# Layer 2 of a two-layer kernel: the 1024-wide product transposed, the unrounded quantisation left out, the low parts on VectorE

## The edit

The matrix products of the hidden rows are turned round: the weight is now the stationary side, so the hidden values come out with the 1024 features on the partitions and the tokens along the row, which is the form that the second product needs; nothing of them is transposed afterwards. Scaling to the absolute maximum, clipping and scaling back is left out, in both products. The rows are normalised before the first product, and mean and mean square of the hidden rows come out of TensorE: the mean from a column of ones beside the second weight, from which its column means are taken once (`column_sums`, `centre_weights`), and the mean square from squares that VectorE folds to 256 columns and TensorE sums (`square_sums`). All low parts are made on VectorE. The loop has NP rounds in place of NP + 2: all work of a pair up to its output lies in its own round, and the Newton steps stand alone. The router's load is issued behind the first load of `x`, and the last pair is finished on VectorE. Parts of the diff, cut where "..." stands:

```diff
+        hidT = [W[:, 2048 * i:2048 * i + 2048] for i in range(2)]
+        wpj2 = W[:, 4096:4096 + FF1 // P * ZW // 2].bitcast(F16).rearrange("p (c n) -> p c n", n=ZW)
+        sq = W[:, 5152:7200]
+        attT = W[:, 7200:7200 + GT * D].rearrange("p (s k n) -> p s k n", s=2, k=KH)
+        hiT = [A[:, 1024 * i:1024 * i + 1024].bitcast(F16) for i in range(2)]
+        loT = [A[:, 2048 + 1024 * i:3072 + 1024 * i].bitcast(F16) for i in range(2)]
...
-            def low(n):
-                pool.wait_ge(hi_ready, n + 1)
-                pool.tensor_tensor(lo16[n % GT], hid[n // GT % 2][:, n % GT, :], hi16[n % GT], ALU.subtract)\
-                    .then_inc(lo_ready, 1)
-
-            def finish(n):
-
-                q_, t = n % GT, n // GT + NP * (n % GT)
-                pool.wait_ge(zu_ready, n + 1)
-                pool.wait_ge(s1_ready, n // GT + 1)
-                then(pool.tensor_tensor(zu[:, q_, :], zu[:, q_, :], s1[n // GT % 2][:, q_, :], ALU.mult))
-                pool.tensor_tensor(x[:, t, :], x[:, t, :], zu[:, q_, :], ALU.add).then_inc(out_ready, 1)
+            def finish(p):
+
+                pool.wait_ge(zu_ready, GT * p + GT)
+                pool.wait_ge(s1_ready, p + 1)
+                then(pool.tensor_tensor(zu, zu, s1[p % 2], ALU.mult))
+                pool.tensor_tensor(pair(x, p), pair(x, p), zu, ALU.add).then_inc(out_ready, 1)
...
-            for p in range(NP + 2):
+            for p in range(NP):
+                attend(p)
                 if p + 4 < NP:
                     total(p + 4)
-                if p < NP:
-                    attend(p)
-                if p >= 2:
-                    for q_ in range(GT):
-                        finish(GT * (p - 2) + q_)
                 if p + 3 < NP:
                     add_gated(p + 3)
                 if p + 1 < NP:
                     score_products(p + 1)
-                if p < NP:
-                    for q_ in range(GT):
-                        low(GT * p + q_)
+                if p < LAST:
+                    finish(p)
...
-            def gelu(n):
-                q_ = n % GT
-                sc.wait_ge(scale_ready, 2 * (n // GT) + 2)
+            def gelu(p, j):
+
+                n = 4 * p + j
                 sc.wait_ge(fc_ps, n + 1)
-                if n >= 2 * GT:
-                    sc.wait_ge(lo_ready, n - 2 * GT + 1)
-                sc.activation(hid[n // GT % 2][:, q_, :], two[1][:, :], ACT.Gelu, scale=fcscale[n // GT % 2][:, q_:q_ + 1],
-                              accum_out=hsum[:, q_:q_ + 1]).then_inc(gelu_ready, 1)
-
-            def square(n):
-                q_ = n % GT
-                sc.wait_ge(nmean_ready, n // GT + 1)
-                sc.activation(sq[q_], hid[n // GT % 2][:, q_, :], ACT.Square, bias=nmean[:, q_:q_ + 1], scale=1.0,
-                              accum_out=ssq[:, q_:q_ + 1]).then_inc(sq_ready, 1)
-
-            def take_hT(n):
-                sc.wait_ge(hT1_ps, n + 1)
-                if n >= 2:
-                    sc.wait_ge(z_ps, n - 1)
-                sc.activation(hiT[n % 2], bk_(4).bitcast(F16), ACT.Copy).then_inc(hT1_ready, 1)
-                sc.activation(loT[n % 2], bk_(5).bitcast(F16), ACT.Copy).then_inc(hT1_ready, 1)
-
-            def high_hidden(n):
-
-                sc.wait_ge(clip_ready, n + 1)
-                if n >= GT:
-                    sc.wait_ge(hT1_ps, n - GT + 1)
-                sc.activation(hi16[n % GT], hid[n // GT % 2][:, n % GT, :], ACT.Copy).then_inc(hi_ready, 1)
+                if p >= 2 and j % 2 == 0:
+                    sc.wait_ge(lo_ready, 2 * (p - 2) + j // 2 + 1)
+                sc.activation(hidT[p % 2][:, 512 * j:512 * j + 512], bk_(2 + n % 3), ACT.Gelu, scale=gwv[:, 0:1])\
+                    .then_inc(gelu_ready, 1)
+
+            def square(p, h):
+
+                sc.wait_ge(gelu_ready, 4 * p + 2 * h + 2)
+                if p:
+                    sc.wait_ge(sqsum_ready, p)
+                sc.activation(sq[:, HALF * h:HALF * h + HALF], hidT[p % 2][:, HALF * h:HALF * h + HALF], ACT.Square)\
+                    .then_inc(sq_ready, 1)
+
+            def high(p, h):
+
+                sc.wait_ge(gelu_ready, 4 * p + 2 * h + 2)
+                if p >= 2:
+                    sc.wait_ge(z_ps, p - 1)
+                sc.activation(hiT[p % 2][:, HALF * h:HALF * h + HALF], hidT[p % 2][:, HALF * h:HALF * h + HALF], ACT.Copy)\
+                    .then_inc(hi_ready, 1)
...
             def gate2(p):
-                sc.wait_ge(z_ps, GT * p + GT)
+                sc.wait_ge(zhalf_ready, p + 1)
+                if p:
+                    sc.wait_ge(zu_ready, GT * p)
                 for q_ in range(GT):
-                    sc.activation(tz[:, q_, :], bk_(7)[:, D * q_:D * q_ + D], ACT.Tanh, scale=zhalf[p % 2][:, q_:q_ + 1])\
+                    sc.activation(tz[:, q_, :], z_bank(q_)[:, 0:D], ACT.Tanh, scale=zhalf[p % 2][:, q_:q_ + 1])\
                         .then_inc(ztanh_ready, 1)
 
-
-            gate(0)
-            gate(1)
-            gate(2)
-            high_q(0)
+            for p in range(3):
+                gate(p)
+            high_x(0)
             take_qkv(0)
-            gelu(0)
-            high_q(1)
-            gelu(1)
-            for q_ in range(GT):
-                square(q_)
-            for p in range(NP + 2):
-                if p < NP:
-                    own_value(p)
-                    half_tanh(p)
-                if 1 <= p <= NP:
-                    take_s1(p - 1)
-                if p >= 2:
-                    gate2(p - 2)
+            gelu(0, 0)
+            gelu(0, 1)
+            high(0, 0)
+            gelu(0, 2)
+            gelu(0, 3)
+            for p in range(NP):
+                own_value(p)
+                half_tanh(p)
+                high(p, 1)
+                for h_ in range(2):
+                    square(p, h_)
+                if p + 1 < NP:
+                    high_x(p + 1)
+                if p + 3 < NP:
+                    gate(p + 3)
+                take_attT(p)
                 if p + 1 < NP:
                     take_qkv(p + 1)
-                if p + 3 < NP:
-                    gate(p + 3)
+                gate2(p)
+                take_s1(p)
                 if p + 1 < NP:
-                    gelu(GT * (p + 1))
-                if 1 <= p <= NP:
-                    take_hT(GT * (p - 1))
-                if p + 1 < NP:
-                    gelu(GT * (p + 1) + 1)
-                if p + 2 < NP:
-                    high_q(p + 2)
-                if p < NP:
-                    take_attT(p)
-                if 1 <= p <= NP:
-                    take_hT(GT * (p - 1) + 1)
-                if p < NP:
-                    for q_ in range(GT):
-                        if p + 1 < NP:
-                            square(GT * (p + 1) + q_)
-                    for q_ in range(GT):
-                        high_hidden(GT * p + q_)
+                    gelu(p + 1, 0)
+                    gelu(p + 1, 1)
+                    high(p + 1, 0)
+                    gelu(p + 1, 2)
+                    gelu(p + 1, 3)
...
+            def centre_weights():
+
+                ve.wait_ge(cs_ps, 1)
+                ve.memset(wpj2[:, :, D:D + 1], 1.0)
+                ve.scalar_tensor_tensor(out=wpj2[:, :, 0:D], in0=wpjT[:, :, :], scalar=float(FF1),
+                                        in1=bk_(2)[:, 0:D].unsqueeze(1).to_broadcast([P, FF1 // P, D]), op0=ALU.mult,
+                                        op1=ALU.subtract).then_inc(wpj2_ready, 1)
...
+            def newton(cols):
 
                 v, y, t_, i_ = nv[:, cols], ny[:, cols], nt2[:, cols], ni[:, cols]
-                if k:
-                    ve.wait_ge(dve, newton_at[0])
-                if k == 0:
-                    ins = ve.tensor_scalar(i_, v.bitcast(I32), 1, None, ALU.logical_shift_right)
-                elif k == 1:
-                    ins = ve.tensor_scalar(y.bitcast(I32), i_, -1.0, RSQRT_SEED, ALU.mult, ALU.add)
-                elif k % 3 == 2:
-                    ins = ve.tensor_tensor(t_, y, y, ALU.mult)
-                elif k % 3 == 0:
-                    ins = ve.scalar_tensor_tensor(out=t_, in0=t_, scalar=-0.5, in1=v, op0=ALU.mult, op1=ALU.mult)
-                else:
-                    ins = ve.scalar_tensor_tensor(out=y, in0=t_, scalar=1.5, in1=y, op0=ALU.add, op1=ALU.mult)
-                newton_at[0] = mark(ins)
+                then(ve.tensor_scalar(i_, v.bitcast(I32), 1, None, ALU.logical_shift_right))
+                then(ve.tensor_scalar(y.bitcast(I32), i_, -1.0, RSQRT_SEED, ALU.mult, ALU.add))
+                for _ in range(3):
+                    then(ve.tensor_tensor(t_, y, y, ALU.mult))
+                    then(ve.scalar_tensor_tensor(out=t_, in0=t_, scalar=-0.5, in1=v, op0=ALU.mult, op1=ALU.mult))
+                    then(ve.scalar_tensor_tensor(out=y, in0=t_, scalar=1.5, in1=y, op0=ALU.add, op1=ALU.mult))
...
+            def normalise(p):
+
+                if p >= 2:
```

(258 more changed lines are left out.)

76 lines of the change are left out of this document (27 added, 49 removed).

## What the kernel has to compute

```python
def layer_norm(x):
    mean = jnp.mean(x, axis=-1, keepdims=True)
    var = jnp.var(x, axis=-1, keepdims=True)
    return (x - mean) / jnp.sqrt(var + EPS)

def absmax_quant(x):
    gamma = jnp.max(jnp.abs(x), axis=-1, keepdims=True)
    x_hat = jnp.clip(x * Q_B / gamma, -Q_B + EPS, Q_B - EPS)
    return x_hat * gamma / Q_B
...
def bitlinear(x, w):
    xn = layer_norm(x)
    x_hat = xn + jax.lax.stop_gradient(absmax_quant(xn) - xn)
    w_hat = w + jax.lax.stop_gradient(ternarize_weights(w) - w)
    return jnp.einsum('bsd,od->bso', x_hat, w_hat)
h = bitlinear(x, w_fc)
h = jax.nn.gelu(h, approximate=False)
return bitlinear(h, w_proj)
...
xn = _layernorm(x, axis=-1)
s = _L1_attn_ref(xn, L1_attn_weight_qkv, L1_attn_weight_proj)
g = _silu(_L1_ffn_ref(xn, L1_ffn_w_fc, L1_ffn_w_proj))
x = x + s * g
```

## Baseline

| | before |
|---|---|
| time, median of 3 runs | 491.03 us (490.85 to 491.95) |
| profiled execution, its own time | 490.49 us |
| its span | 488.7 us |
| busy: PE, DVE, ACT, POOL | 368.1, 325.1, 237.0, 310.6 us |
| busy tenths of the last 15 slices: PE | 065776876779683 |
| busy tenths of the last 15 slices: DVE | 668999999999930 |
| busy tenths of the last 15 slices: ACT | 137686958769661 |
| busy tenths of the last 15 slices: POOL | 653967966967872 |
| mean granted TensorE clock | 0.918 |

### One profiled run, no edit

One profiled execution on the slowest core, in us unless ns is written; L12 is line 12 of the kernel. 1 busy time (PEld: TensorE's weight loads), 2 busy tenths in 40 slices (PEclk: granted clock), 3 DMA queues, 4 the chain that ended last, 5 costly groups with the idle time before them and its releaser, 6 DMA issues.

```text
span 488.7 us, 7254 instructions
## 1 busy us (share of the span) xinstructions
PE 368.1 (75%) x2202; PEld 277.2 (57%) x2202; DVE 325.1 (67%) x923; ACT 237.0 (48%) x531; POOL 310.6 (64%) x306
## 2 busy tenths in 40 slices
PE   0999868689998698979997960065776876779683
PEld 0974344577786586768786850033464564556562
DVE  4929991855554354656675540668999999999930
ACT  1344323624443247434444430137686958769661
POOL 5520005378786777888887863653967966967872
PEclk9999998899999989989999995579798989989877
DMA  8660056978778879768877555700000000000010
GB/s 300 235 188 0 1 154 221 280 166 201 189 185 247 222 168 234 173 139 188 183 175 175 98 60 138 233 2 0 1 1 11 13 23 1 23 21 12 11 34 32
DMA packets 37561, 57.89 MB, mean 118 GB/s; under 512 B 6075, under 2 KB 27155, under 8 KB 37139
## 3 DMA queue, kind: packets, MB, share of 16 engines
q1 hardware_dynamic: 25235, 38.55, 24.2%
q0 software_dynamic: 12288, 18.88, 21.0%
HBM read 39.69 MB, written 17.73 MB: 117 GB/s over the span
## 4 chain that ended last, share of the span: by engine, by line
DVE 34%; PE 30%; DMA 12%; issue 12%; POOL 7%; ACT 3%; POOLq 0%; SPq 0%; ACTq 0%; DVEq 0%
DMA acc_d<-W,idxE 7%; PE two L1414 4%; PE two L1330 4%; DVE W L1185 4%; DMA W<-tok_d,idxE 3%; DVE nv L1164 3%; PE two L1426 3%; PE two L1366 2%; PE two L1288 2%; DVE nv L1165 2%; POOL acc_d L448 2%; PE two L1239 2%; PE two L1403 2%; PE two L1530 2%; PE two L1299 2%
## 5 line engine op out<-in xcount | busy, mean ns | idle before, releaser
L448 POOL DMA_INDIRECT acc_d<-W,idxE x64 | 102.8, 1607 | 29.0 <-issue 15.1
L428 POOL DMA_INDIRECT W<-tok_d,idxE x56 | 55.4, 989 | 62.8 <-DMA tok_d<-F 46.0
L1035 DVE SCALAR_TENSOR_TENSOR W<-W,two 128x88 f32<-128x88 f32 x64 | 15.6, 243 | 58.8 <-ACT W L650 58.6
L634 ACT ACTIVATE W<-two 128x256 f32<-128x256 f32 x64 | 24.4, 381 | 49.8 <-PE two L1403 49.1
L1490 PE MATMUL two<-wfcT,F 128*128 128x512 f16 x128 | 32.4, 399 | 7.2 <-ACT W L706 7.2
L1366 PE MATMUL two<-A,v 128*128 128x128 f32 x256 | 32.2, 280 | 6.0 <-issue 6.0
L491 POOL TENSOR_TENSOR F<-W,F 128x1024 f16<-128x1024 f32 x16 | 33.7, 2129 | 4.6 <-ACT F L727 4.1
L1467 PE MATMUL two<-ident,F 128*128 128x128 f32 x32 | 6.5, 336 | 39.7 <-DVE F L1121 39.7
L1366 PEld LDWEIGHTS two<-A,v 128*128 128x128 f32 x256 | 31.1, 194 | 8.2 <-issue 7.6
L1004 DVE TENSOR_SCALAR W<-two,W 128x256 f32<-128x256 f32 x56 | 26.8, 478 | 11.2 <-PE two L1426 7.1
L1403 PE MATMUL two<-ident,W 128*128 128x128 f32 x112 | 22.9, 288 | 13.0 <-DMA W<-tok_d,idxE 10.8
(11 more groups left out here) (223 smaller groups left out, 1052.3 us busy)
## 6 DMA issues: line engine op xcount, KB each, us to landing
W<-in_gu SPq DMA_DIRECT2D x20, 352.0 KB
F<-in_gu SPq DMA_DIRECT2D x12, 352.0 KB
acc_d<-xn SPq DMA_DIRECT2D x8, 512.0 KB, 4.3
W<-in_dn SPq DMA_DIRECT2D x20, 176.0 KB
F<-in_dn SPq DMA_DIRECT2D x12, 176.0 KB
x<-in_q SPq DMA_DIRECT2D x4, 512.0 KB, 6.5
A<-in_Wo SPq DMA_DIRECT2D x1, 2048.0 KB, 12.4
tok_d<-xn SPq DMA_DIRECT2D x4, 512.0 KB, 4.0
```

Of the source, the lines that this page charges most:

```text
L428: pool.indirect_dma_start(out=xg[n % XR], out_offset=None, in_=tok_d[:, :], in_offset=bass.IndirectOffsetOnAxis(ap=idxE[:, n:n + 1], axis=0))\
L448: pool.indirect_dma_start(out=acc_d[n % 2][:, :], out_offset=bass.IndirectOffsetOnAxis(ap=idxE[:, n:n + 1], axis=0), in_=ysb[n % YS], in_o ...
L634: sc.activation(xgT[n % 2], bk_(2)[:, 0:D].rearrange("p (k n) -> p k n", k=KH), ACT.Copy)\
```

## A guess before measuring

A serial loop through three engines was to bound layer 2: start 328 us, six rounds of 18.7 (112), then 17, 14 and 5 give a 476 us span; 2 added, less up to 1, for 477 us, range 465 to 488.

## Timing with the edit

The kernel now needs 4.2% less time.

The changed kernel takes 470.49 us (468.98 to 472.97, 4 runs) against 491.07 us (490.85 to 491.95, 4 runs): a ratio of 0.9583, interval 0.9538 to 0.9627. The profiled execution took 469.96 us and its span is 468.0 us, at a mean granted clock of 0.937.

The account below looks back on a forecast made before the run.

Parts of the forecast that it names:

- VectorE sets the pace before: Layer 2 of the kernel before: VectorE is busy 19.79 us of a 20 us stretch and sets the round.
- The tail behind VectorE shrinks, which gives as much as the shorter round: End of layer 2: GpSimd and TensorE work from about 448.5 to 481 us shrinks, gaining as much as the shorter round.
- A loop through three engines of 18.7 us a round: Layer 2 after the change: unstaggered work passes serially through three engines, its pieces and handovers summing to 18.7 us.
- VectorE's 14 us of work a pair: Layer 2 after the change: VectorE's own work was estimated at 14 us a pair, below the 18.7 us round.
- Little for VectorE's tiny operations that GpSimd holds up: In the 18.7 us round: only little was allowed for held-up operations, such as the 2-wide one at 1.62 us.
- The start, the last rounds, the end: Layer 2: first round starts about 328 us, six rounds of 18.7, a seventh of 17, last pair 14, store 5.
- The 5 us for the store: End of the kernel: 5 us from the last pair's last VectorE result, for the store.
- Slower by half clock and by GpSimd in the Newton steps, 493 us: Serial loop: TensorE at half clock in gaps, GpSimd hindering Newton steps; 21 us a round, about 493 us; slower 0.07.

Follow-up runs that it names:

- the kernel with the first Gelus ahead: The changed kernel with the next pair's first two Gelus moved ahead of this pair's gate and attention copies on ScalarE: 473.50 us, ratio 0.9645.

## Review

### Why the prediction was right, and where it was not

**The cause of the gain.** Leaving the quantisation (scaling to the absolute maximum, clipping, scaling back) out brought it. With that part alone in the kernel before (transposes, GpSimd's low parts and staggered loop kept), layer 2 took 154.3 us against 178.6, and the kernel 466.33 us; the whole change took 155.9 and 470.49. With two maxima, two scalings and two clips a pair put back on VectorE, the changed kernel took 503.2 us, more than the 491 to 492 of the kernel before. The rest of the change takes a great deal of work away, GpSimd's busy time alone fell from 301 us (quantisation left out alone) to 266.5, ScalarE's from 235 to 204.5, but none of it reached the end: it came with a loop that is not staggered, whose round is 18.47 us where the staggered one took 17.0. Layer 2 can be split at the row statistics of the last pair (at 411.62 us with the quantisation left out alone, at 425.87 in the changed kernel). Up to there the first took 96.6 us and the changed kernel 113.7, 17.2 more; from there to the end they took 57.8 and 42.1, 15.7 less. So what the longer way to the last pair loses is about what the shorter end gives. The transposed product and the new order of the loop were not run apart from each other, and neither was the quantisation of the 256-wide rows apart from that of the hidden rows.

**VectorE sets the pace before.** Right. It was busy 19.79 of 20 us, and taking the quantisation from it alone moved layer 2 by 24 us. But busy is not all work: part of that time VectorE's operations were held up by GpSimd's. In the chain of the kernel before:

```profile
387.42 1.86 DVE nv L1165
...
398.60 3.44 DVE W L1185 x2
```

The first is an operation of two columns, which took 0.17 us in the kernel with the quantisation left out alone. The second is the pair of 1024-wide scalings, and the same shapes took 1.55 us where GpSimd was idle (with the work put back into the changed kernel). That is more than 3 us of a round of 20.

**The tail behind VectorE shrinks, which gives as much as the shorter round.** The tail was misread. The prediction had VectorE caught up at 448.5 us, but that is only where the chain leaves it; VectorE scaled and clipped the last pair's hidden rows until 468.3, 20.4 us before the end of the span. In time the end did shrink: from the row statistics of the last pair (at 428.44 us before, 425.87 after) to the end of the span it took 60.3 us before and 42.1 after, and the way up to them 118.3 and 113.7. As a statement of what the change is worth, the step failed: the kernel with the quantisation left out alone kept the long end (57.8 us), saved 21.8 us on the way to it, and ended as early.

**A loop through three engines of 18.7 us a round.** Close in total, 18.47 measured, in part by luck, as misses cancel; and the chain runs through VectorE and ScalarE alone, as the terms of the sum do. VectorE's 14 us of work a pair were 14.9 busy, with waits for GpSimd in it. Low part 1.60 us for 1.1, spreads 1.6 for 1.2, Newton steps 3.8 for 3.0, folding 2.4 for 2.2: most of the surplus is VectorE waiting for GpSimd. Statistics of the rows 1.3 for 2.0, the gate and attention copies 1.6 for 1.9. "Little for VectorE's tiny operations that GpSimd holds up" was too low: the square of the mean (1.20 us for two columns, 0.16 alone) and the first Newton step (1.14, 0.17 alone) cost 2.0 us a round between them. And the step left out that a second branch, through TensorE, is nearly as long: with the held operations set free by moving VectorE's gate behind the half scale, the chain went through TensorE, the rounds took 16.9 us at full clock and up to 19.8 at 0.83, and the time stayed (469.23 us).

**The start, the last rounds, the end.** The first round started at 328.3 us (first low part at 330.0, less 1.75), forecast 328. Seven rounds were forecast at 129 us and took 124.5 (330.0 to 454.5): the first was 20.3, four were 18.5, and the last two were 15.6 and 14.65 and not 18.7 and 17. In those two there is no gate for a later pair, GpSimd's two operations behind it are gone, and the chain runs over TensorE at full clock. The last pair took 13.1 us for 14. The 5 us for the store were mis-sized: 2.1 measured, from VectorE's last addition to the end of the span; in the kernel before it was 4.0 from GpSimd's last addition (which ended at 484.65). The prediction names no row for this term. Terms of 4.7, 0.9 and 2.9 us make up the 8 us between the forecast span of 476 and the 468.0 measured.

**Slower by half clock and by GpSimd in the Newton steps, 493 us.** Both happened, in part: GpSimd was in the way of the Newton steps in each of the middle rounds, and the clock was 0.79 to 0.84 in four of the eight half rounds from 350.36 us on. The round stayed at 18.47 us whichever half had the low clock.

### What to carry to other kernels

A change that takes work away and reorders the loop at once should be split before it is credited: here the part that took work from the full engine was worth all of it, and the larger rewrite around it nothing that could be measured on balance. With all work of a pair done in its own round, the round was here the longest path through the engines and not the fullest engine, and two reorderings of one path each did not shorten the time, as a second path was nearly as long. Whether the freed engines pay once the loop is staggered again was not run. If a tail at the end of a loop disappears, look at what the round paid for it. And an engine that is busy all the time may be held up by a neighbour for part of it: compare the length of an operation with the same one where the neighbour is idle.

### What the runs showed of the hardware

A VectorE operation of two columns, and one of six, lasted until GpSimd's operation beside it ended. In the timeline of the changed kernel:

```profile
375.39 1.27 POOL L471 TENSOR_TENSOR F<-F,A 128x512 f32<-128x512 f32 x1 [3.82 <-DVE F L1064]
375.49 1.19 DVE L1125 TENSOR_TENSOR msq<-st 128x2 f32<-128x2 f32 x1
...
376.74 1.27 POOL L472 TENSOR_TENSOR x<-x,F 128x512 f32<-128x512 f32 x1
376.91 1.13 DVE L1054 TENSOR_SCALAR ni<-nv 128x6 int32<-128x6 int32 x1
```

Both GpSimd operations end within 0.03 us of the VectorE operation they overlap (376.66 and 376.68; 378.01 and 378.04), and with GpSimd idle the same two took 0.16 and 0.17 us. It goes the other way too: GpSimd's 512-wide addition of the finished pair took 1.27 us in the changed kernel and 2.13 us in the kernel with the first Gelus ahead, where VectorE's 1024-wide low part had begun first (365.97, GpSimd's at 366.50). The statistics of the rows, one input each, stayed at 0.74 us beside GpSimd's work. By the Trainium skill, page "SBUF — State Buffer", section "Who interferes with whom", a VectorE instruction with two SBUF inputs contends with a GpSimd instruction that reads SBUF, and one in a two-port mode contends as well, the second to issue being blocked until the first ends. The trace agrees for L1125 (two inputs) with 1.19 against 0.16 us. L1054 has one input and was held up too, 1.13 against 0.17 us, which would fit the two-port case; no run shows which mode it ran in.

Size did not protect an operation: what it costs is set by the neighbour's length. Longer VectorE work put in front of the tiny operations made them cheap again: with two 1024-wide reductions ahead of them the same two took 0.29 and 0.17 us.
